# Per-batch linear attention, column-blocked products, twelve projections in a row and two expert result buffers

### What does this kernel compute?

```python
def _L0_xattn_ref(x1, x2, wq, wk, wv, wo, bo):      # x1 (128, 32, 256), x2 (128, 257, 256), 16 heads of 16
    q, k, v = heads(x1 @ wq.T), heads(x2 @ wk.T), heads(x2 @ wv.T)
    attn = softmax(einsum('bhnd,bhmd->bhnm', q, k) * SCALE)
    return merge(einsum('bhnm,bhmd->bhnd', attn, v)) @ wo.T + bo

def _L0_attn_ref(x, mask, Wq, bq, Wk, bk, Wv, bv, Wo, bo):
    q, k = phi(heads(x @ Wq.T + bq)), phi(heads(x @ Wk.T + bk))     # phi = elu + 1
    v = heads(x @ Wv.T + bv)
    kv_prefix = cumsum(einsum('bhnd,bhne->bhnde', k, v), axis=2)
    k_prefix = cumsum(k, axis=2)
    numer = einsum('bhnd,bhnde->bhne', q, kv_prefix)
    denom = einsum('bhnd,bhnd->bhn', q, k_prefix)[..., None]
    return merge(numer / (denom + 1e-6)) @ Wo.T + bo

def _L0_ffn_ref(x, Wg, W1, W2, W3):                 # 8 experts, the best 2 of each token
    top_vals, top_idx = top_k(x @ Wg, 2)
    weights = softmax(top_vals) at top_idx
    return sum over e of ((silu(x @ W1[e]) * (x @ W2[e])) @ W3[e]) * weights[..., e]

x = x + _L0_xattn_ref(layernorm(x), ctx_1024, ...)
x = x + _L0_attn_ref(layernorm(x), ...)
x = x + _L0_ffn_ref(layernorm(x), ...)
```

### What was edited?

It does five things. The scores of a tile are computed for each batch apart: for each half of the heads and each of four batches, 32 keys against 8 heads x 32 queries, into 32 rows of c_ps. One mask instruction spreads the result to the 128x128 matrices of all heads. The numerators come out transposed: the values of a head with their ones column, widened to 32 columns, are the loaded matrix and the scores are the moving one; ScalarE copies the 128x512 result (into the memory of qk_min) and four transposes bring it back into f_ps. Projection groups of six matrix products, one in each unit, become two groups in each second unit. The expert counts use fp32r. The expert results have two buffers, each with its own row indices; the additions to the output stay one after another, but the wait for the last one stands just in front of the DMA.

```diff
--- before
+++ after
...
         padding = sb("padding", [P, ROW])
-        to_row = sb("to_row", [P, 1], i32)
+        to_row = [sb(f"to_row{k}", [P, 1], i32) for k in range(2)]
         expert_hi = sb("expert_hi", [P, E * W_EXPERT], f32r)
...
         bias_sb = att("bias_sb", [P, 3, D])
-        v_aug = att("v_aug", [P, H, HD + 1])
+        v_aug = att("v_aug", [P, H, 2 * HD])
         token_row_sb = att("token_row_sb", [P, 2])
...
         chosen = att("chosen", [P, TOPK, E])
-        chosen_any = att("chosen_any", [P, E])
+        chosen_any = att("chosen_any", [P, E], f32r)
         pos = att("pos", [P, E])
...
         wg_sb = att("wg_sb", [P, C, E])
-        tri_sb = att("tri_sb", [P, 2, P])
+        tri_r = att("tri_r", [P, 2, P], f32r)
         attention.close()
+        num_t = qk_min
...
         hid_lo = sb("hid_lo", [P, FC, P], f32r)
-        ye = sb("ye", [P, D])
+        ye = [sb("ye", [P, D])[:], padding[:, 0:D]]
         expert_lo = sb("expert_lo", [P, E * W_EXPERT], f32r)
...
         av_done, av_step, merged_out = sem("av_done"), sem("av_step"), sem("merged_out")
+        num_out, nt_done = sem("num_out"), sem("nt_done")
         mt_done, mt_out = sem("mt_done"), sem("mt_out")
...
                     if not (isinstance(i, int) and i < 2):
-                        sp.wait_ge(sc2_done, (i - 1) * G)
+                        sp.wait_ge(sc2_done, (i - 1) * C)
                     sp.dma_start(piece, w_expert[i]).then_inc(piece_in, 16)
...
                              (expert_row_sb[:], expert_row), (token_row_sb[:], token_row),
-                             (causal_sb[:], causal), (tri_sb[:], tri), (expand_sb[:], expand),
+                             (causal_sb[:], causal), (num_t[:, 0:2], tri), (expand_sb[:], expand),
                              (tile_row_sb[:], tile_row), (bias_qk_sb[:], bias_qk), (wg_sb[:], wg)):
...
                         round_ctx(i + b // 2, (b + 2) % BT)
+                    if rest and u == 15:
+                        act.wait_ge(av_done, i)
+                        if not (isinstance(i, int) and i < 2):
+                            act.wait_ge(nt_done, i - 1)
+                        nc.scalar.copy(num_t[:], c_ps[:].rearrange("p (k n) -> p k n", k=G)).then_inc(num_out, 1)
                     if rest and u == 9:
...
-                        pool.wait_ge(av_done, 2 * TILES)
+                        pool.wait_ge(nt_done, TILES)
                         pool.wait_ge(x1b_done, TILES)
...
                         if not (isinstance(i, int) and i < 2):
-                            pool.wait_ge(sc2_done, (i - 1) * G)
+                            pool.wait_ge(sc2_done, (i - 1) * C)
                         split_phi(nc.gpsimd, 1).then_inc(phi1_out, 1)
...
-            def add_tile(t):
+            def add_tile(t, k):
+                pool.wait_ge(info_kept, t + 1)
+                apart(pool)
+                nc.gpsimd.tensor_copy(to_row[k][:], row_info[:, bass.ds(t, 1), 0]).then_inc(to_row_out, 1)
+                pool.wait_ge(to_row_out, t + 1)
+                pool.wait_ge(ye_out, t + 1)
...
                     pool.wait_ge(ye_stored, 16 * t)
-                pool.wait_ge(info_kept, t + 1)
-                apart(pool)
-                nc.gpsimd.tensor_copy(to_row[:], row_info[:, bass.ds(t, 1), 0]).then_inc(to_row_out, 1)
-                pool.wait_ge(to_row_out, t + 1)
-                pool.wait_ge(ye_out, t + 1)
                 apart(pool)
                 pool.indirect_dma_start(out.rearrange("t p d -> (t p) d"),
-                                        bass.IndirectOffsetOnAxis(ap=to_row[:], axis=0), ye[:], None,
+                                        bass.IndirectOffsetOnAxis(ap=to_row[k][:], axis=0), ye[k], None,
                                         compute_op=ALU.add).then_inc(ye_stored, 16)
...
             pool.wait_ge(zero_in, 16 * (E + 2))
-            add_tile(0)
-            with pool.Fori(1, MOE_TILES) as t:
-                add_tile(t)
+            add_tile(0, 0)
+            with pool.Fori(0, MOE_TILES // 2) as k:
+                add_tile(2 * k + 1, 1)
+                add_tile(2 * k + 2, 0)
             pool.wait_ge(ye_stored, 16 * MOE_TILES)
...
                 .then_inc(setup, 1)
+            nc.vector.tensor_copy(tri_r[:], num_t[:, 0:2]).then_inc(setup, 1)
             nc.vector.tensor_copy(row_next[:], expert_row_sb[:, 1]).then_inc(setup, 1)
...
-                dve.wait_ge(av_done, 2 * (t + 1))
-                ps = c_ps[:, 0:H * (HD + 1)].rearrange("p (h d) -> p h d", h=H)
+                dve.wait_ge(nt_done, t + 1)
+                ps = f_ps[:].rearrange("p (h d) -> p h d", h=H)
                 nc.vector.tensor_scalar(den[:], ps[:, :, HD], ATT_EPS, None, ALU.add).then_inc(av_step, 1)
...
                 if not first(t):
-                    dve.wait_ge(av_done, 2 * t)
+                    dve.wait_ge(av_done, t)
                 nc.vector.tensor_tensor(v_aug[:, :, 0:HD], f_ps[:, 0:D].rearrange("p (h d) -> p h d", h=H),
...
-            def mask_scores(t, g):
-                dve.wait_ge(sc2_done, t * G + g + 1)
-                src = (c_ps, f_ps)[g % 2][:].rearrange("p (j n) -> p j n", j=JH)
-                nc.vector.tensor_tensor(a_t[:, g * JH:(g + 1) * JH], src,
-                                        causal_sb[:].unsqueeze(1).broadcast_to([P, JH, P]), ALU.mult)\
+            def mask_scores(t):
+                dve.wait_ge(sc2_done, (t + 1) * C)
+                src = c_ps[:].rearrange("p (h n) -> p h n", h=H).unsqueeze(2).broadcast_to([P, H, BT, NQ])
+                msk = causal_sb[:].rearrange("p (b n) -> p b n", b=BT).unsqueeze(1).broadcast_to([P, H, BT, NQ])
+                nc.vector.tensor_tensor(a_t[:].rearrange("p h (b n) -> p h b n", b=BT), src, msk, ALU.mult)\
                     .then_inc(sc2_out, 1)
...
                         if not (isinstance(i, int) and i < 2):
-                            dve.wait_ge(sc2_done, (i - 1) * G)
+                            dve.wait_ge(sc2_done, (i - 1) * C)
                         split_phi(nc.vector, 0).then_inc(phi0_out, 1)
...
                         weigh(i - 2)
-                    if rest and u == 15:
-                        mask_scores(i - 1, 3)
...
                         rank(i - 2)
-                    if rest and u in (12, 13, 14):
-                        mask_scores(i - 1, u - 12)
+                    if rest and u == 13:
+                        mask_scores(i - 1)
             iterations(dve, body)
...
-            def copy_y(t):
+            def copy_y(t, k):
                 dve.wait_ge(y_done, t + 1)
-                if not first(t):
-                    dve.wait_ge(ye_stored, 16 * t)
-                nc.vector.tensor_scalar(ye[:], bank[4][:, 0:D], row_info[:, bass.ds(t, 1), 1], None, ALU.mult)\
+                if not (isinstance(t, int) and t < 2):
+                    dve.wait_ge(ye_stored, 16 * (t - 1))
+                nc.vector.tensor_scalar(ye[k], bank[4][:, 0:D], row_info[:, bass.ds(t, 1), 1], None, ALU.mult)\
                     .then_inc(ye_out, 1)
...
             hidden_rows_v(0)
-            with dve.Fori(1, MOE_TILES - 1) as t:
+            def tile_step(t, k):
                 hidden_remainder(t - 1)
...
                 hidden_rows_v(t)
-                copy_y(t - 1)
+                copy_y(t - 1, k)
+            tile_step(1, 0)
+            dve.wait_ge(zero_in, 16 * (E + 2))
+            with dve.Fori(1, MOE_TILES // 2) as k:
+                tile_step(2 * k, 1)
+                tile_step(2 * k + 1, 0)
             hidden_remainder(MOE_TILES - 2)
...
             hidden_rows_v(MOE_TILES - 1)
-            copy_y(MOE_TILES - 2)
+            copy_y(MOE_TILES - 2, 1)
             hidden_remainder(MOE_TILES - 1)
-            copy_y(MOE_TILES - 1)
+            copy_y(MOE_TILES - 1, 0)
...
             query(0)
-            def attend(part):
-                for h in range(part * H // 2, (part + 1) * H // 2):
-                    last = mm(c_ps[:, h * (HD + 1):(h + 1) * (HD + 1)], a_t[:, h], v_aug[:, h],
-                              start=True, stop=True)
+            def batch_scores(t):
+                for c in range(C):
+                    pe.wait_ge((phi0_out, phi1_out)[c], t + 1)
+                    for b in range(BT):
+                        rows = slice(b * NQ, (b + 1) * NQ)
+                        last = mm(c_ps[rows, c * 2 * P:(c + 1) * 2 * P].rearrange("p (j n) -> p j n", n=NQ),
+                                  qk_phi[:, C + c, rows], phi_heads[:, c, :, rows], start=True, stop=True)
+                    last.then_inc(sc2_done, 1)
+            def attend(t):
+                pe.wait_ge(sc2_out, t + 1)
+                for k in range(G):
+                    for j in range(JH):
+                        h = k * JH + j
+                        last = mm(c_ps[32 * j:32 * j + 32, k * P:(k + 1) * P], v_aug[:, h], a_t[:, h],
+                                  start=True, stop=True)
                 last.then_inc(av_done, 1)
```

(48 more changed lines are left out.)

### Where does the old version spend its time?

One profiled execution on the slowest core, in us unless ns is written; L12 is line 12 of the kernel. 1 busy time (PEld: TensorE's weight loads), 2 busy tenths in 40 slices (PEclk: granted clock), 3 DMA queues, 4 the chain that ended last, 5 costly groups with the idle time before them and its releaser, 6 DMA issues. The chain is left out here.

```text
span 1835.6 us, 48335 instructions
## 1 busy us (share of the span) xinstructions
PE 1685.1 (92%) x15066; PEld 1363.3 (74%) x15067; DVE 1078.4 (59%) x2717; ACT 844.6 (46%) x2457; POOL 871.7 (47%) x991
## 2 busy tenths in 40 slices
PE   6999999999999999999999999999995599999996
PEld 6777777777777777777777777777774488777875
DVE  2566666666666666666666666666654445545543
ACT  5555555555555555555555555555540122222221
POOL 4455555555555555555555555555542133333333
PEclk9999999999999999999999999999996799999998
DMA  4212111211111122112112112112116533232232
GB/s 129 62 55 61 57 54 55 71 54 58 59 54 57 58 62 61 54 55 60 57 54 65 61 54 63 54 54 60 57 36 210 134 52 51 47 52 49 49 52 34
DMA packets 89516, 115.87 MB, mean 63 GB/s; under 512 B 9616, under 2 KB 74640, under 8 KB 89360
## 3 DMA queue, kind: packets, MB, share of 16 engines
q1 hardware_dynamic: 70240, 84.78, 16.0%
q0 software_dynamic: 17520, 30.35, 7.5%
q10 hardware_dynamic: 1728, 0.37, 0.1%
HBM read 79.61 MB, written 35.86 MB: 63 GB/s over the span
## 5 line engine op out<-in xcount | busy, mean ns | idle before, releaser
L397 ACT COPY prob_t<-bank 128x512 f32<-128x512 f32 x256 | 150.3, 587 | 322.3 <-PE bank L1117 322.3
L429 ACT ACTIVATE prob<-score_ps,neg_max 128x257 f32<-128x257 f32 x512 | 239.9, 477 | 71.1 <-DVE neg_max L716 70.4
L716 DVE TENSOR_REDUCE neg_max<-score_ps 128x2 f32<-128x514 f32 x256 | 176.7, 690 | 135.7 <-PE score_ps L1105 135.6
L579 POOL TENSOR_TENSOR ctx_lo<-ctx_sb,ctx_hi 128x516 fp32r<-128x516 f32 x128 | 166.5, 1301 | 162.2 <-ACT ctx_hi L378 161.6
L1281 PE MATMUL bank<-phi_heads,qk_phi 128*128 128x512 f32 x256 | 130.6, 613 | 47.0 <-ACT q_hi L412 39.4
L723 DVE TENSOR_TENSOR k_lo<-bank,k_hi 128x258 fp32r<-128x258 f32 x256 | 107.6, 421 | 106.5 <-ACT k_hi L386 106.4
L1117 PE MATMUL bank<-ident_sb,prob 128*128 128x128 f32 x1024 | 168.5, 287 | 0.0
L263 POOL TENSOR_TENSOR phi_heads<-qk_phi,head_mask_sb 128x1024 f32<-128x1024 f32 x32 | 89.1, 2784 | 150.1 <-DVE qk_phi L914 150.1
L517 ACT CAST hid_hi<-score_ps 128x512 fp32r<-128x512 f32 x71 | 41.7, 587 | 237.2 <-PE score_ps L1321 237.2
L686 POOL DMA_INDIRECT out<-ye,to_row x71 | 111.1, 1565 | 81.3 <-DVE ye L1027 75.9
L386 ACT CAST k_hi<-bank 128x258 fp32r<-128x258 f32 x256 | 98.2, 384 | 110.3 <-PE bank L1086 110.3
(11 more groups left out here) (165 smaller groups left out, 4368.2 us busy)
## 6 DMA issues: line engine op xcount, KB each, us to landing
ctx_sb<-ctx_t SPq DMA_DIRECT2D x128, 257.0 KB, 3.2
phi_heads<-w_expert SPq DMA_DIRECT2D x32, 384.0 KB, 3.0
w_rest<-phi_heads SPq DMA_DIRECT2D x32, 384.0 KB, 2.3
expert_lo<-w_rest POOLq DMA_DIRECT2D x8, 1536.0 KB, 10.8
xe<-routed SPq DMA_DIRECT2D x71, 129.0 KB, 2.1
x_ln<-x SPq DMA_DIRECT2D x32, 128.0 KB, 2.4
x_res<-x SPq DMA_DIRECT2D x32, 128.0 KB, 2.8
out<-x SPq DMA_DIRECT2D x32, 128.0 KB, 1.7
```

Source lines behind the costliest of these rows:

```text
L397: nc.scalar.copy(prob_t[:, v % 2], pt_ps[:].rearrange("p (g m n) -> p g m n", g=2, m=2))\
L429: nc.scalar.activation(prob[:, g], score_ps[:, half, 0:M], ACT.Exp, bias=neg_max[:, 2 * v + half:2 * v + half + 1], scale=1.0, accum_out=r ...
L579: nc.gpsimd.tensor_tensor(ctx_lo[:, b % 2], ctx_sb[:], ctx_hi[:, b % 2].bitcast(f32), ALU.subtract).then_inc(ctx_lo_out, 1)
L716: nc.vector.tensor_reduce(neg_max[:, 2 * v:2 * v + 2], score_ps[:, :, 0:M], AX, ALU.max, negate=True)\
```

### What were the times without the change?

| what | value |
|---|---|
| time, median of 3 | 1834.3 us (1832.92 to 1836.59) |
| profiled execution: its time, its span | 1837.4 us, 1835.6 us |
| busy share of the span: PE, DVE, ACT, POOL | 92%, 59%, 46%, 47% |
| L1281, scores: 256 records (two for each product) | 130.6 us busy, 47.0 idle before them (39.4 behind ACT, q_hi, L412) |
| L1152, numerators: 1024 records | 118.7 us busy |
| from L1254 to L1254 of the next tile, in the timeline of PE | 800.28 to 843.18 us |
| projections: the first pair of records behind float32 products, and each pair after it | 0.33, 0.24 us from start to start |
| expert stage, from the start of one result copy to the next | 1603.96 to 1609.35 us |
| tenths of PE's clock granted, in 40 slices | 9 in all but the two at the change of stage, 6 and 7 |
| chain of waits: DMA that adds ye to out | 15% of the span |

### What was expected?

The prediction took TensorE to set the time in the attention stage, busy 378.5 of 400 us. From 1834 us it took 186 for attention and 9 for the expert stage, giving 1639, stated as 1638, range 1595 to 1690.

### What happened to the run time?

Faster: a run takes 8.9% less time than it did.

The changed kernel takes 1670.4 us (1667.96 to 1673.31) against 1834.3 us: ratio 0.911, 95% interval 0.909 to 0.912. That is 164 us less. The prediction was 1638 us.

What follows compares the result with a forecast made beforehand.

Steps and rivals of the forecast that it cites:

- How long the new products took: Attention stage: scores and numerators take 1.2 us each a tile, falling by 4.3 and 1.9 us; transposes back add 0.6.
- The forecast of 5.8 us a tile: Attention stage: 7.0 us a tile saved, less 1.2 for new waits, gives 5.8 x 32 = 186 us.
- twelve projections in a row as a gain: Attention stage: twelve projections in a row save eight switches of 0.09 us, about 0.6 us a tile.
- the old wait of 1.4 us before the second score product: Attention stage: 1.39 us of waiting, counted in the 5.5 us a tile of the old scores, goes.
- gave back 1.2 us for new ones: Attention stage: 1.2 us a tile is lost to waits that come up when PE is quicker.
- a falling clock as the way to a slower kernel: Attention stage: new waits drop the clock to 1.2 GHz for a fifth of it, giving 1870 us; chance of slower 0.03.
- the old products at their durations: Attention stage: old scores cost 5.5 us a tile with 1.39 of waiting, old numerators 3.7.
- PE's busy time, 292.7 of 300 us, as its work: Expert stage: with two buffers TensorE's own work sets the pace, so the stage gives at most 7.3/300, about 9 us.

### Why the time fell by 164 us, and why that was 32 us less than forecast

**The main cause.** The new causal scores and numerators carry the gain. With the scores and numerators of before and the rest of the change kept, the kernel took 1862.3 us; with all of the change 1670.4 us. With the new scores and numerators and projections in groups of six, as before, the attention stage ended at 1292.1 us, against 1443.5 us before the change: 151 us from this part (with the one-pass counts). The second result buffer gives 31 us net, and twelve projections in a row take about 15 us away: 151 - 15 + 31 = 167, the difference of the two profiled spans (1835.6 and 1667.9 us).

**How long the new products take was right.** The prediction took 1.2 us each for scores and numerators, from 4.1 and 3.7, and 0.6 for the transposes back, because the value products, which write four blocks of 32 output rows in turn, did 512 columns in under half the time of one product of 512. The trace has durations of 1.28, 1.08 and 0.60 us. That the overlap is a reason was tested: with the same 16 numerator products ordered so that four in a row write the same block, they took 2.46 us a tile and not 1.08, and the kernel 1687.1 us. The rest of the step, from 3.7 to 2.46 us, goes with what else changed (128x32 matrices are loaded and 128 columns moved, in place of 128x128 and 17) and was not taken apart. The Trainium skill, "TensorE: Matmul & The Clock Gate", section "Measured speedup vs the span model", gives 2.38 times for three blocks of 32 output rows with 512 columns; it is of the kind seen here, where four blocks in turn made 16 products of 128 columns 2.46/1.08 = 2.3 times as fast as the blocked order.

**The attention stage gave 137 us and not 186.** The forecast of 5.8 us a tile had 0.6 for the regrouped projections, 19 us in 32 tiles, and 5.2 for all else, 166 us. With groups of six, all else gave 151 us; the regrouping took 15 us away where 19 were to come. So 34 of the 49 us that are missing lie at the regrouping and 15 at the rest.

**The step that failed first: twelve projections in a row as a gain.** The prediction counted eight saved switches of 0.09 us, 0.6 us a tile (eight times 0.09 is 0.7), and no wait for them. Back in groups of six, the changed kernel took 1654.1 us, 16 us less. The switches are real: PE's work rises by about 0.8 us a tile with groups of six. But its idle time falls by 1.4, from 3.3 us a tile (34.2 of 400 us at 38.7 us a tile) to 1.9 (20.1 of 400 at 38.1), which is less than before the change (2.3: 21.5 of 400 us at 42.9). The prediction let the old wait of 1.4 us before the second score product go and gave back 1.2 us for new ones, so idle time was to fall by 0.2 us. With groups of six it fell by 0.4; with twelve in a row it rose by 1.0.

One such stretch shows why. From the start of the first product by WO1 (the output projection of cross-attention) to that of the normalised transposes two of the 16 units later there were 5.36 us before the change, 5.35 with groups of six (782.54 to 787.89) and 5.34 with twelve in a row:

```profile
831.75 1.03 PE L1223 MATMUL bank<-w_sb,o_tail 128*128 128x256 f32 x4
...
837.11 0.44 PE L1059 MATMUL bank<-ident_sb,xn 128*128 128x128 f32 x2 [0.46 <-DVE xn L711]
```

```profile
828.52 1.03 PE L1261 MATMUL bank<-w_sb,o_tail 128*128 128x256 f32 x4
...
833.86 0.44 PE L1076 MATMUL bank<-ident_sb,xn 128*128 128x128 f32 x2 [1.04 <-DVE xn L721]
```

In between stand VectorE's sum and statistics, GpSimd's root and VectorE's scaling, a chain whose length did not change. With twelve in a row PE has less to do meanwhile and waits 1.04 us; it waited 0.34 and 0.46 before the change (the first ahead of the value products) and 0.34 and 0.45 with groups of six.

Twelve in a row also changed the order beside another chain: they put a projection ahead of the batch scores and the next tile's queries that used to stand behind them. From the cross-attention scores of unit 12 to the next tile's scores there are 798.02 to 808.41 = 10.39 us with groups of six, and 805.22 to 816.30 = 11.08 with twelve. GpSimd needs 10.25 us in both kernels from its head mask to the end of the heads' split, with 1.4 us of pauses in it, of which 0.95 are a wait for VectorE, and with twelve PE stands 0.69 us waiting for its end. With this split moved ahead of other GpSimd work, the wait was gone and the kernel took 1662.6 us: 8 us came back, and PE's wait on the exponentials grew from 2.8 to 7.2 us in 400. So the wait on the heads is one cause of the loss, shown; the other half lies in the waits on the normalised rows, the values and the head mask, which are shorter or absent with groups of six; these were not separated.

In the scores of before, the same regrouping did far more harm: with it (and the one-pass counts) the attention stage ended 56 us later. The wait on the queries' copy rose from 1.4 to 2.4 us a tile, and the mean granted clock over 1200 us fell from 1.00 to 0.97, with half of full speed, 1.2 GHz in place of 2.4, right behind one such wait. With one product moved so that this wait went, the clock rose to 0.99 and the time fell from 1862.3 to 1801.3 us. The prediction named a falling clock as the way to a slower kernel. The changed kernel escapes it: its mean granted clock is 1.00 from 80 to 1180 us. What brings the clock down was not found. The kernel with the product moved has no wait above 1.1 us, as the changed kernel, and yet 0.98 over the same 1100 us; the kernel before the change waited 1.39 us and had 1.00.

**The second: the old products were counted too dear.** The prediction took the old products at their durations, 4.1 and 3.7 us, and had scores and numerators save 2.9 + 1.9 = 4.8 us of PE's work a tile beside the waits. But a duration overlaps the next instruction. From start to start the old products cost 3.71 and 3.56 us and the new ones, with the transposes back, 2.94: 4.3 us saved, 0.5 less than forecast. That is 16 us in 32 tiles, and with it PE's work fell from 40.6 (378.5 of 400 us at 42.9) to 35.4 us a tile (365.9 of 400 at 38.7), 5.2 where 5.6 were forecast.

**The third, on the other side: the expert stage gave 31 us and not 9.** The prediction took PE's busy time, 292.7 of 300 us, as its work. It was not: part of a wait lay under the modelled end of a product. Before the change the rows of the weight loads (PEld) show it. Here the transposes and the down products of one expert tile, before and after:

```profile
1604.20 0.38 PE L1059 MATMUL score_ps<-ident_sb,xe 128*128 128x128 f32 x2
...
1604.64 0.56 PEld L1333 LDWEIGHTS bank<-expert_hi,hid_hi 128*128 128x128 f32 x4 [0.29 <-issue]
1604.64 0.75 PE L1333 MATMUL bank<-expert_hi,hid_hi 128*128 x4
```

```profile
1505.67 0.38 PE L1076 MATMUL score_ps<-ident_sb,xe 128*128 128x128 f32 x2
...
1505.78 0.54 PEld L1355 LDWEIGHTS bank<-expert_hi,hid_hi 128*128 128x128 f32 x4
1505.80 0.72 PE L1355 MATMUL bank<-expert_hi,hid_hi 128*128 x4
```

From start to start these are 0.44 us before, of which the PE rows show no part as idle, and 0.13 us after. In the next tile before, it was 0.58 us, with 0.20 shown as idle. One tile takes 1505.80 - 1500.94 = 4.86 us, where it took 5.4 in the row that the prediction read and 5.3 on average. The second buffer is the cause: with one buffer put back, and the changed order of GpSimd's waits kept, the kernel took 1722.5 us, 5.57 us from one result copy to the next, which stood waiting for the addition to land. That is 52 us above the changed kernel, more than the 31 us net, as with the changed order one buffer is slower than it was before the change.

The two misses had opposite signs: 49 us too much in the attention stage, 22 too little in the expert stage. That they partly cancel was luck, and 1638 us came nearer to 1670 us by it.

### What carries over to other kernels?

Work taken off a busy TensorE comes back only where no chain through the other engines has a fixed length beside it: for each stretch between a product and the product that needs its result, compare the chain's length with the work that is left. Put each change of order on trial by itself: here 0.8 us a tile of saved switching cost 1.4 us of waiting. Size a product by its start and that of the next instruction, not by its duration. Where an engine is nearly full by its busy time, look at the weight loads' idle time too: a busy share of 98% hid about 0.3 of 5.3 us here (4.86 us a tile was reached, and the idle time shown was 0.13 us). Small products that write different blocks of 32 output rows should alternate between the blocks, which took 1.08 us in place of 2.46.

### What did the hardware show that was not expected?

In the kernel with the old scores and twelve projections in a row, a wait of 2.37 us of TensorE was followed by half clock for several microseconds (0.84 from 660 to 662 us, 0.50 in the next two and 0.80 in the two after them), in some tiles and not in others with the same wait. With one product moved, and no wait above 1.1 us, the clock still fell in some tiles, once at 644 us (0.59 in the two us from there), when PE had worked without a wait since 635.89 us. Waits of 1.39 us, in the kernel before, left the mean at 1.00. So the length of the last wait does not settle it, and what does is open.

The indirect DMA that adds 128 rows of 256 values to the output takes 1.56 us to issue and another 2.4 to 2.6 us until the copy that waits for it starts, so additions from one buffer that stand one after another take about 4 us each, beside the copy and the way to the issue.
